# Low weight parts moved from GpSimd to VectorE, eleven copies moved to ScalarE, and new instruction orders

**Trace summary.** One profiled execution on the slowest core, in us unless ns is written; L12 is line 12 of the kernel. 1 busy time (PEld: TensorE's weight loads), 2 busy tenths in 40 slices (PEclk: granted clock), 3 DMA queues, 4 the chain that ended last, 5 costly groups with the idle time before them and its releaser, 6 DMA issues.

```text
span 556.1 us, 11903 instructions
## 1 busy us (share of the span) xinstructions
PE 513.3 (92%) x4206; PEld 440.6 (79%) x4206; DVE 465.6 (84%) x988; ACT 291.8 (52%) x558; POOL 171.4 (31%) x304
## 2 busy tenths in 40 slices
PE   3779898999999999999999888898999999999987
PEld 2568787898989989989889676667798888878776
DVE  3799899998888988898899989799889898968454
ACT  4767445355455545554675636662645464544522
POOL 3766633345335343344344112121111112010010
PEclk9799999999999999999999988899999999999999
DMA  8920200000000000000134110000000000000000
GB/s 278 368 82 2 76 1 1 1 2 1 2 0 0 0 0 0 0 0 0 58 87 124 58 48 1 2 2 1 11 11 2 12 1 11 2 11 2 11 11 10
DMA packets 17069, 17.92 MB, mean 32 GB/s; under 512 B 2816, under 2 KB 14208, under 8 KB 17024
## 3 DMA queue, kind: packets, MB, share of 16 engines
q1 hardware_dynamic: 16592, 16.74, 9.6%
q10 hardware_dynamic: 432, 0.59, 0.3%
HBM read 16.27 MB, written 1.05 MB: 31 GB/s over the span
## 4 chain that ended last, share of the span: by engine, by line
PE 70%; DVE 16%; issue 6%; POOL 3%; ACT 2%; DMA 1%; SPq 0%; DVEq 0%; POOLq 0%; ACTq 0%
PE bank L1914 13%; PE bank L1920 12%; PE bank L1915 11%; PE bank L1916 11%; PE bank L2017 5%; PE bank L1995 4%; PE bank L1984 4%; PE bank L2204 3%; PE bank L2187 2%; PE bank L2052 2%; PE bank L2174 2%; DMA W1raw<-in_Wv 1%; POOL rs L468 1%; DVE Mx L1402 1%; DVE ss L1224 1%
## 5 line engine op out<-in xcount | busy, mean ns | idle before, releaser
L468 POOL TENSOR_TENSOR rs<-rs,neg_half 128x4 f32<-128x4 f32 x64 | 66.1, 1033 | 5.0
L797 ACT ACTIVATE V<-bank 128x512 f32<-128x512 f32 x64 | 38.5, 602 | 33.1 <-PE bank L2187 33.1
L435 POOL TENSOR_TENSOR var<-mv,eps 128x1 f32<-128x1 f32 x32 | 6.7, 209 | 156.5 <-DVE mv L1456 101.5
L1402 DVE TENSOR_REDUCE Mx<-bank 128x4 f32<-128x512 f32 x64 | 43.8, 688 | 9.5 <-PE bank L2174 9.4
L1914 PE MATMUL bank<-W1h,xfT 128*128 128x352 f32 (+1 forms) x128 | 47.1, 368 | 3.6 <-issue 1.2
L478 POOL TENSOR_TENSOR Pr<-Pr,rinv 128x512 f32<-128x512 f32 x32 | 34.1, 1067 | 52.1 <-DVE rinv L1271 52.0
L1914 PE MATMUL bank<-W1h,xaT 128*128 128x512 f32 (+1 forms) x80 | 33.8, 422 | 9.6 <-DVE Qs L1251 5.3
L1916 PE MATMUL bank<-W1h,xfT 128*128 128x352 f32 (+1 forms) x128 | 41.4, 323 | 0.0
L1915 PE MATMUL bank<-W1l,xfT 128*128 128x352 f32 (+1 forms) x128 | 41.4, 323 | 0.0
L466 POOL TENSOR_TENSOR rs<-ss,p_eps 128x4 f32<-128x4 f32 x64 | 15.0, 235 | 78.3 <-DVE ss L1224 66.1
L1914 PE MATMUL bank<-Woh,OTh 128*128 128x256 f32 x128 | 37.3, 291 | 0.0
(11 more groups left out here) (216 smaller groups left out, 1652.2 us busy)
## 6 DMA issues: line engine op xcount, KB each, us to landing
W1raw<-in_Wq SPq DMA_DIRECT2D x9, 256.0 KB, 5.3
Woraw<-in_Wo SPq DMA_DIRECT2D x4, 512.0 KB
W1raw<-in_e_gate SPq DMA_DIRECT2D x8, 176.0 KB, 2.7
W1raw<-in_e_up SPq DMA_DIRECT2D x8, 176.0 KB, 3.0
stage<-in_WuT SPq DMA_DIRECT2D x1, 1024.0 KB
stage<-in_WgT SPq DMA_DIRECT2D x1, 1024.0 KB
stage<-in_WdT SPq DMA_DIRECT2D x1, 1024.0 KB
out_x<-X SPq DMA_DIRECT2D x8, 128.0 KB, 1.7
```

The source lines that it names most:

```text
L468: e.tensor_tensor(rs[:, cols], rs[:, cols], neg_half[:, cols], ALU.pow).then_inc(rs_done, 1)
L797: e.activation(E2[:, j % 4, :], sa_bank[:, :], ACT.Exp, scale=float(D1) ** -0.5)\
L1402: e.tensor_reduce(Mx[:, a:a + HG * (HG - 1) + 1:HG], scored[:, :] .rearrange("p (h k) -> p h k", h=HG), AX.X, ALU.max).then_inc(smax_done, 1)
```

**Old kernel.**

| | before |
|---|---|
| time, median of 3 runs | 558.29 us (557.49 to 558.79) |
| the profiled execution, its own time / its span | 558.15 us / 556.1 us |
| busy TensorE / VectorE / ScalarE / GpSimd | 513.3 / 465.6 / 291.8 / 171.4 us |
| mean granted TensorE clock | 0.984 |
| opening, 0 to 80 us: TensorE, VectorE busy | 60.2, 63.8 us |
| crossing, 290 to 370 us: TensorE, VectorE busy | 70.6, 71.9 us |
| last 36 us, 520 to 556 us: TensorE, VectorE busy | 30.3, 17.9 us |

**Reference program.**

```python
# layer 0: 16 heads of 128; RMS norm on q and k; then a ternary SiLU feed-forward, 256 -> 1024 -> 256
x = x + tanh(g_xattn[0]) * L0_xattn(layernorm(x), ctx, Wq, Wk, Wv, Wo, gq, gk)
x = x + tanh(g_ffn[0]) * L0_ffn(layernorm(x), ternary(W_up), ternary(W_gate), ternary(W_down))
# layer 1: 32 heads of 8 with rotary positions; then 8 experts of 176, the best 2 weighted per row
x = x + tanh(g_xattn[1]) * L1_xattn(layernorm(x), ctx, pos, Wq, Wkv, Wout, bout)
x = x + tanh(g_ffn[1]) * L1_ffn(layernorm(x), gate_w, w_gate, w_up, w_down)
```

**Patch.** Four low parts (the second halves of weight chunks 2 to 5) are made by VectorE in a new function `split_second` instead of by GpSimd. Eleven copies out of PSUM go from VectorE to ScalarE: `save_pt` of batches 0 and 1 (eight), `t1q_save` of batches 0 and 1, and `t2_save` of batch 0. The lists of batch 7, between the layers and the first layer-1 step are one list, `crossing`; the last two steps are one list, `closing`. All lists, the bodies of both loops among them, have a new order on ScalarE, VectorE and TensorE, and GpSimd's differ too. The waits stay with the steps; `c_save` and the first `move_v` have one or two more. The matmuls and their shapes are the same.

```diff
@@ helpers
-        def steps(e, step, last_step):
-            for i in range(1, B):
-                step(i, i + 1 < B, i + 2 < B, i + 3 < B)
-            last_step(B)
+        def steps(step):
+            for i in range(2, B - 1):
+                step(i, i + 2 < B, i + 3 < B)
@@ GpSimd, opening
                 rms_q(0, 0)
                 rms_k(0, 0)
-                split_lo0(0, 2)
                 rms_q(0, 1)
+                rms_k(0, 1)
                 ln_a(1)
-                rms_k(0, 1)
-                split_lo0(0, 3)
                 rms_q(0, 2)
+                rms_k(0, 2)
                 normalise(0, 0)
-                rms_k(0, 2)
                 normalise(0, 1)
                 rms_q(0, 3)
                 rms_k(0, 3)
-                split_lo0(0, 4)
                 normalise(0, 2)
                 rms_q(1, 0)
                 rms_k(1, 0)
-                split_lo0(0, 5)
                 normalise(0, 3)
...
@@ ScalarE
             def c_save(b):
                 e.wait_ge(qkv_done, b + 1)
+                wait_ge(e, va_done, 2 * (b - 1))
...
+            def t1q_save(b):
+                e.wait_ge(t1_done, b + 1)
+                wait_ge(e, sc_done, SG * b)
+                e.activation(QT1.rearrange("p t q -> p (t q)"), m1[:, :].bitcast(F16), ACT.Copy).then_inc(t1q_saved, 1)
+
+            def t2_save(b):
+                e.wait_ge(t2_done, b + 1)
+                wait_ge(e, st_done, SG * b)
+                e.activation(QT2.rearrange("p t q -> p (t q)"), m2[:, :].bitcast(F16), ACT.Copy).then_inc(t2_saved, 1)
+
+            def save_pt(b, g):
+                e.wait_ge(pt_done, GROUPS * b + g + 1)
+                wait_ge(e, o_done, GROUPS * b + g)
+                e.activation(PT[:, :], tq_bank[:, :], ACT.Copy).then_inc(pt_saved, 1)
...
@@ VectorE
+            def split_second(c):
+                e.wait_ge(stage_hi, 2 * c + 2)
+                hi, lo, src = chunk_half(c, 1)
+                e.tensor_tensor(lo, src, hi.bitcast(F32), ALU.subtract).then_inc(lo_second, 1)
...
@@ TensorE, crossing (part: the first layer-1 step, before a list of its own behind d_turn(0))
+                attn_out(0)
+                shifted_group(1, 0)
+                score_group(2, 1)
+                shifted_group(1, 1)
+                shifted_group(1, 2)
+                av_group(1, 0)
+                d_turn(0)
+                shifted_group(1, 3)
+                score_group(2, 2)
+                expert_gate(0, 0)
+                c_turn(3)
...
@@ TensorE, layer0_step (the loop over batches 3 to 6; part)
                 project_v(i, 1)
+                turn_hidden(i - 2, 0)
                 turn_p(i - 1, 3)
+                out_project(i - 1, 1)
                 scores(i, 0)
+                values(i - 1, 3)
+                turn_k(i, 1)
+                turn_q(i, 1)
                 project_v(i, 2)
-                out_project(i - 1, 1)
-                values(i - 1, 3)
-                turn_hidden(i - 2, 0)
-                turn_q(i, 1)
                 project_q(i, 2)
                 project_k(i, 2)
+                out_project(i - 1, 2)
                 turn_p(i, 0)
-                turn_k(i, 1)
-                out_project(i - 1, 2)
```

More of the change, by code:

```diff
@@ L309, in last, with batches @@
             return min(t, SLOTS - 1) if isinstance(t, int) else t
-        def batches(e, opening, step, last_batch):
+        def batches(e, opening, step):
             opening()
@@ L578, in layer0_step, with crossing, layer1_step @@
                 rms_k(i, 2)
[L579 removed]
                 normalise(i, 1)
                 rms_q(i, 3)
+                ln_a(i + 1)
+                ln_f(i - 1)
                 rms_k(i, 3)
                 normalise(i, 2)
[L585 to L587 removed]
+            def crossing():
+                rms_q(7, 0)
+                rms_k(7, 0)
                 ln_c(0)
[L589 to L603, removed]
+                normalise(6, 3)
+                rms_q(7, 1)
+                rms_k(7, 1)
+                normalise(7, 0)
+                rms_q(7, 2)
+                rms_k(7, 2)
+                ln_f(6)
+                normalise(7, 1)
+                add_bias(0)
+                rms_q(7, 3)
+                rms_k(7, 3)
+                ln_c(1)
+                normalise(7, 2)
                 ready_layer1()
[L605 to L607 removed]
+                normalise(7, 3)
+                ln_f(7)
                 ln_c(2)
                 ln_c(3)
[L610 removed]
                 add_bias(1)
+                ln_d(0)
+                weights(0)
+                ln_c(4)
+                ln_d(1)
                 add_bias(2)
                 add_bias(3)
[L614 to L618 removed]
+                add_bias(4)
+            def layer1_step(i, frt, far):
                 weights(i - 1)
@@ L624, in layer1_step, with closing @@
                     add_bias(i + 3)
-            def last_step(i):
-                weights(i - 1)
-            steps(e, layer1_step, last_step)
+            def closing():
+                weights(6)
+                ln_d(7)
+                weights(7)
+            batches(e, opening, layer0_step)
+            crossing()
+            steps(layer1_step)
+            closing()
         @block.scalar
@@ L853, in opening @@
[L853 to L858, removed]
[L859 to L868 removed]
+                save_v(0, 3)
@@ L975, in layer0_step, with crossing @@
                 save_kt(i, 3)
[L977 to L999, removed]
-                exponentials(i, 1)
-                out_hi(i, 0)
-                save_qt(i, 2)
-                square_q(i, 3)
-                save_kt(i, 2)
-                square_k(i, 3)
-                split_hi(i, B - 1, 1)
-                ffn_in_hi(i - 1)
-                save_v(i, 3)
-                exponentials(i, 2)
+            def crossing():
+                square_q(7, 0)
+                square_k(7, 0)
+                save_v(7, 0)
+                out_hi(6, 2)
+                exponentials(6, 3)
+                tanh_up(5, 1)
+                save_qt(7, 0)
+                save_kt(7, 0)
+                square_q(7, 1)
+                square_k(7, 1)
+                sines(7)
+                hidden_hi(5, 0)
+                exponentials(7, 0)
+                out_hi(6, 3)
+                square_q(7, 2)
+                square_k(7, 2)
+                save_v(7, 1)
+                save_qt(7, 1)
+                save_kt(7, 1)
+                split_hi(7, 7, 0)
+                hidden_hi(5, 1)
+                save_v(7, 2)
+                exponentials(7, 1)
+                save_qt(7, 2)
+                out_hi(7, 0)
+                square_q(7, 3)
+                square_k(7, 3)
+                save_kt(7, 2)
+                ffn_in_hi(6)
@@ L1097, in layer1_step, with closing @@
                 ht_hi2(i - 1, 3)
+                move_v(i + 1)
                 d_inputs(i)
-                if nxt:
-                    move_v(i + 1)
-            def last_step(i):
-                tanh_chunk(i - 1, 0)
-                route(i - 1)
-                tanh_chunk(i - 1, 1)
-                tanh_chunk(i - 1, 2)
-                ht_hi2(i - 1, 0)
-                tanh_chunk(i - 1, 3)
-                ht_hi2(i - 1, 1)
-                ht_hi2(i - 1, 2)
-                ht_hi2(i - 1, 3)
-            steps(e, layer1_step, last_step)
+                if far:
+                    c_ctx(i + 3)
+            def closing():
+                exp_group(7, 0)
+                exp_group(7, 1)
+                exp_group(7, 2)
+                tanh_chunk(6, 0)
+                exp_group(7, 3)
+                route(6)
+                exp_group(7, 4)
+                ov_save(7, 0)
+                exp_group(7, 5)
+                tanh_chunk(6, 1)
+                exp_group(7, 6)
+                exp_group(7, 7)
+                ov_save(7, 1)
+                ht_hi2(6, 0)
+                tanh_chunk(6, 2)
+                ht_hi2(6, 1)
+                ot2_save(7)
+                tanh_chunk(6, 3)
+                ht_hi2(6, 2)
+                ht_hi2(6, 3)
+                d_inputs(7)
+                tanh_chunk(7, 0)
+                route(7)
+                tanh_chunk(7, 1)
+                tanh_chunk(7, 2)
+                ht_hi2(7, 0)
+                tanh_chunk(7, 3)
+                ht_hi2(7, 1)
+                ht_hi2(7, 2)
+                ht_hi2(7, 3)
+            batches(e, opening, layer0_step)
+            crossing()
+            steps(layer1_step)
+            closing()
         @block.vector
@@ L1752, in _ @@
-            batches(e, opening, layer0_step, last_batch)
-            def between_layers(i):
-                lnc_stats(1)
+                sum_q(7, 0)
+                shift_scores(6, 3)
+                sum_k(7, 0)
+                scale_q(7, 0)
+                out_lo(6, 2)
+                scale_k(7, 0)
+                row_sums(6, 3)
+                angles()
+                act_up(5, 1)
+                sum_q(7, 1)
+                sum_k(7, 1)
+                times_gate(5, 1)
```

(314 more changed lines are left out.)

890 lines of the change are left out of this document (406 added, 484 removed).

**Forecast.** The prediction took TensorE to bound layer 0's middle and VectorE to set the pace in the opening's second stretch. It summed 558.3 - 4 (opening) - 3 (crossing) - 0.5 (end) to about 551 us, range 544 to 558.

**Effect.** About level: a run takes 0.48% less time than it did.

| | before | changed |
|---|---|---|
| time, median | 558.29 us | 555.31 us (555.18 to 555.63, 5 runs) |
| ratio to before | | 0.9952, 95% interval 0.9936 to 0.9968 |
| the profiled execution, its own time / its span | 558.15 / 556.1 us | 555.31 / 553.4 us |
| busy TensorE / VectorE / ScalarE / GpSimd | 513.3 / 465.6 / 291.8 / 171.4 us | 516.6 / 458.3 / 299.8 / 159.7 us |

The kernel is 3.0 us faster.

A forecast was written before the change was run, and what follows sets the result against it.

The forecast's parts named there:

- The two loops, put at nothing in the sum: Middle of layer 0: TensorE busy for all 45 us, so new orders only lose; no term for layer-1 steps.
- The way to the other side that was named: Reordered loop bodies: some 0.7 us wait in four layer-0, five layer-1 passes, 6.3 us; ends near 563 us; slower 0.16.
- The opening, 4 us: Opening: project_k and turn_q wait less behind GpSimd's long splits, 4 us of some 12 idle behind the first loads.
- GpSimd's reciprocal roots waiting behind four splits: Opening: roots wait behind four low parts, 9.9 us of GpSimd's queue; VectorE takes them at about 4.9 us.
- The crossing, 3 us: Crossing, 335 to 370 us: TensorE idles 4.7 us; expert matmuls can stand between attention groups; 3 us won.
- TensorE's granted clock, 0.90 from 335 to 370 us: Crossing: TensorE's clock of 0.90 there counted as about 3.5 us worth, beside 4.7 us idle.
- three copies off VectorE between 335 and 370 us: Crossing: three copies leave VectorE there, 2.1 us, where it already has 4.2 us free.
- The end, 0.5 us won: From 520 us: TensorE idles 5.8 us, nearly all the last batch's dependence chain; new order may save 0.5.

**Why the prediction was right in direction and wrong in size.**

The forecast was 551 us, 7.3 us won; 3.0 us were measured (558.29 to 555.31 us, ratio 0.9952). It added 4 us in the opening (up to the start of batch 3), 3 in the crossing (batch 7 and the way into layer 1) and 0.5 at the end, and nothing for the two loops. By the two traces the opening won 4.2 us, the layer-0 loop 0.9 and the crossing 1.3; the layer-1 loop lost 3.1 and the end 0.6.

**The main cause.** The new opening, lists and copies together, wins about 4 us, and the new body of the layer-1 step, the loop that interleaves one batch's attention with the experts of the batch before, gives back about 3. With the opening as before on all four engines the changed kernel took 558.96 us, 3.65 more. With the layer-1 body as before it took 549.56 us; by the traces its five passes fell from 127.1 us back to 124.1, the kernel before's 124.0. Every other trace with one of these two bodies agrees: 127.1 or 127.2 us where the opening alone was altered, 124.0 in the kernel before with only the eight copies of the opening moved. The rest of that lower time lies in the opening and the crossing, where the same lists ran 1.5 and 2.5 us faster at a higher granted clock.

**The two loops, put at nothing in the sum: the step that failed.** Of the middle of layer 0, where TensorE is busy throughout, the forecast said that new orders can win nothing, only lose, and its sum had no term for the layer-1 steps. Both loops moved while the profile showed them full or nearly so. The layer-0 loop won 0.9 us in four passes, though TensorE is busy 45.00 of 45.00 us in a window of it before and after. The layer-1 pass in the middle of the run went from 25.2 to 25.8 us, with TensorE busy 39.87 of 40 us (420 to 460 us) before and 39.58 after, which shows about a third of the loss as idle time. A busy matmul row hides a delay that is shorter than the matmul's modelled length: rows of 0.28 us start 0.12 us apart, so a start that is 0.15 us late shows as no idle time. In TensorE's timeline at the end of a layer-1 pass, before:

```profile
437.96 0.28 PE L1915 MATMUL bank<-Wol,T 128*128 128x256 f32 x1
438.08 0.28 PE L1916 MATMUL bank<-Woh,T 128*128 128x256 f32 x1
438.38 0.44 PE L1920 MATMUL bank<-ident,xn 128*128 128x128 f32 x2
438.58 0.36 PE L1914 MATMUL bank<-Woh,T 128*128 128x256 f32 x1
```

and after, where the second set of transposes (t2) and the norm's (d_turn) stand side by side:

```profile
432.14 0.28 PE L2039 MATMUL bank<-Woh,T 128*128 128x256 f32 x1
432.44 0.62 PE L2278 MATMUL bank<-ident,stage 128*128 128x128 f16 x8
433.18 0.44 PE L2043 MATMUL bank<-ident,xn 128*128 128x128 f32 x2
433.65 0.38 PE L2037 MATMUL bank<-Woh,T 128*128 128x256 f32 x1
```

In the first stretch there is one late start, 0.30 us behind a matmul that others follow after 0.12. In the second there are three: 0.30 ahead of t2, 0.74 from the start of t2's eight transposes to d_turn (0.46 to what follows them before), 0.47 from d_turn to the next down projection (0.20 before). Added over one pass, with the shortest fifth of the intervals behind like matmuls as the usual ones, starts were later than usual by 0.39 us more where the array's shape changes (20 times instead of 18) and by 0.25 us more elsewhere. The two single moves that were tried brought neither part back: with VectorE's split of the score maxima early again the pass took 26.07 us, since the output projection then waited, and with four of the groups that multiply the softmax by the values (av) put together 26.06, since two groups of score matmuls that had run side by side then ran one after the other. With TensorE's new order and the old ones on ScalarE and VectorE the passes took 31 to 35 us. That this body is slower is shown; which of its lists bears the loss is not.

**The way to the other side that was named happened in part.** A new wait of some 0.7 us in each loop pass was given as the strongest way to a slower kernel. The five layer-1 passes lost 0.5 to 0.7 us each, the four layer-0 passes won 0.2 each. It should have been a term of the sum.

**The opening, 4 us: right in size, wrong in reason.** The forecast had GpSimd's reciprocal roots waiting behind four splits of about 2.5 us. With these four put back on GpSimd in the new lists the kernel took 554.21 us, no slower, and batch 3 began at 119.5 us, against 119.1 to 119.6 with them on VectorE in three traces at the same granted clock (1.00 in the first 40 us). The Trainium skill, GPSIMD Engine Reference, section Engine selection, puts GpSimd at about half VectorE's speed in elementwise work with two inputs; the trace agrees, 2.57 us on GpSimd and 1.21 on VectorE for the same split, but here that speed was worth nothing. Nor was it VectorE's load alone: the eight copies alone moved to ScalarE in the old lists left the time within the measurement (ratio 1.0011, 0.9987 to 1.0036). The gain is the order's, and this order needs the copies on ScalarE: with them put back on VectorE it took 566.75 us. Part of the gain came with the clock, of which the forecast said nothing here: the first 40 us were granted 0.91 with the old opening in all three of its traces, and 0.96 or 1.00 with the new one. Batch 3 began at 120.6 us at 0.96 and 1.0 to 1.5 us earlier at 1.00, so by an estimate from these roughly a third of the 4.2 us is clock. Why the clock fell less is not shown.

**The crossing, 3 us: 1.3 in this pair of traces, 1.6 to 3.2 at like clock.** From the start of batch 7 to layer 1's attention residual of batch 1 the changed kernel took 113.2 us, 114.5 before. The forecast counted on TensorE's granted clock, 0.90 from 335 to 370 us; it was 0.85 after, and over the whole crossing 0.94 against 0.96. The clock a crossing meets differs between executions: in six runs that leave the changed crossing as it is it was granted 0.95 and took 111.8 to 112.9 us, and with the layer-1 body as before 0.97 and 110.7. The old crossing took 113.9 us at 0.97, in the kernel before with only the eight copies moved. At like clock the new crossing is thus shorter by 1.6 to 3.2 us. The forecast also took three copies off VectorE between 335 and 370 us. In the kernel before they lie ahead of that stretch:

```profile
314.08 0.68 DVE L1394 COPY stage<-bank 128x1024 f16<-128x1024 f16 x1
331.89 0.69 DVE L1394 COPY stage<-bank 128x1024 f16<-128x1024 f16 x1
334.05 0.69 DVE L1420 COPY stage<-bank 128x1024 f16<-128x1024 f16 x1 [1.47 <-PE bank L2155]
```

VectorE was as busy in the stretch after as before, 30.92 against 30.84 of 35 us. Which part of the crossing's new order won the time is not shown.

**The end, 0.5 us won: it lost 0.6.** From layer 1's attention residual of batch 6 to the end it takes 48.0 us, 47.4 before. The new list took 47.7 to 48.3 us in five further traces and some 50.6 in two where the granted clock fell there, the old one 47.2 in another. No run took this list alone.

**What to carry to other kernels.**

Before a reorder is called free or harmless in a stretch that shows TensorE full, add up the starts of the matmuls over one pass: here losses of 0.2 us a piece didn't show as idle time, and the loop multiplied them. Judge each stage by a milestone instruction that both traces have, and try the lists of a stage as a set, since single moves, and one engine's list alone, mostly break what the others were fitted to. A new order that is better in one stage can be kept there while another stage's old order stays: the changed kernel with the old layer-1 body was the fastest one here, by some 3 us for the body and more for the clock that it met.

**What the runs showed of the hardware that was not expected.**

- A matmul that needs another array shape than the one before it (all 128 rows and columns, 24 or 32 rows, 32 columns) starts about 0.13 us later than usual: 2.62 us in 20 changes of one pass, 2.23 in 18 before, 2.21 in 17 with the groups of 32 columns put together. In the changed kernel's timeline an expert matmul of 352 columns is followed by the next after 0.16 us, and by a matmul of another shape after 0.25:

```profile
446.73 0.32 PE L2038 MATMUL bank<-W1l,xfT 128*128 128x352 f32 x1
446.89 0.32 PE L2039 MATMUL bank<-W1h,xfT 128*128 128x352 f32 x1
447.14 0.64 PE L2327 MATMUL bank<-V,Ks 128*32 128x128 f32 x16
```

  The Trainium skill, TensorEngine Tiling (Array Packing), section Key Properties, says: "Changing tiling mode (not just tile) drains the TensorE"; these intervals agree. By the same section of the Trainium skill different tiles can execute in parallel, and so do two groups of score matmuls on 24 and 32 rows here, 0.37 us for eight matmuls side by side and 0.74 one group after the other.
- The granted clock differs between executions of one kernel on one chip: the changed kernel with the old layer-1 body took 548.20, 548.65, 550.47 and 555.31 us at mean granted clocks of 0.994, 0.994, 0.991 and 0.978. A change of half a per cent stands within that spread.
